# A new order for the tail between attention and experts: scores before outputs, weights turned later

## What was changed

In the tail TensorE turns tile 6's queries and keys and the last key's part of tile 7 between the outputs of the last two sequences; VectorE divides the shares of the first five tiles inside the loop's last step. ScalarE keeps tile 7's keys after three of the four blocks of tile 6's spreading, and TensorE makes tile 7's scores ahead of tile 6's self attention outputs. Dispatch 0 stands ahead of tile 7's output projection, the positions of tile 7 ahead of dispatch 4, and ScalarE keeps the inputs of tiles 0 and 1 earlier in its list. The combine weights of tiles 2 and 3 are turned in the experts' first steps instead of before the last dispatches, and those of tiles 4 to 7 one step later each. VectorE keeps the lower part of tile 5's inputs in place of ScalarE.

```diff
 # TensorE
         outputs(B - 2, (B - 2) % 4, -1)
-        outputs(B - 1, (B - 1) % 4, -1)
         turn_qk(y_)
         turn_last(z)
+        outputs(B - 1, (B - 1) % 4, -1)
         scores(y_)
...
         turn_qk(z)
+        scores(z)
         self_outputs(y_)
-        scores(z)
         project_out(y_)
...
         turn_router(y_)
+        dispatch(0)
         project_out(z)
         logits(y_)
-        dispatch(0)
         dispatch(1)
...
         dispatch(3)
+        positions(z, TT)
         dispatch(4)
-        positions(z, TT)
         turn_weights_of(0)
-        turn_weights_of(1)
         dispatch(z)
         dispatch(y_ - 1)
         dispatch(y_)
-        pe.wait_ge(sm["r_x_kept"], TT + 1)
+        pe.wait_ge(sm["r_x_kept"], TT)
+        pe.wait_ge(sm["r_slot"], PLACE + 5)
...
         up(*place(1))
-        turn_weights_of(2)
+        turn_weights_of(1)
         for m in range(ALL):
             up(*place(m + 2))
             down(*place(m))
-            if m == 0:
-                turn_weights_of(3)
+            if m < 2:
+                turn_weights_of(m + 2)
 # ScalarE
-        def spread_probs(t, blocks=2):
+        def spread_probs(t, first=0, end=2, last_of=2):
...
-            for b in range(blocks):
+            for b in range(first, end):
...
-            last.then_inc(sm["b_pT_act"], 1)
+            if end == last_of:
+                last.then_inc(sm["b_pT_act"], 1)
...
-            for src, dst in zip(inputs_of(t), (XT_hi, XT_lo) if t != order[-1] else (XT_hi,)):
+            for src, dst in zip(inputs_of(t), (XT_hi, XT_lo) if t not in order[-2:] else (XT_hi,)):
...
-        spread_probs(y_, BT)
+        spread_probs(y_, 0, BT - 1, BT)
         keep_self_keys(z)
+        spread_probs(y_, BT - 1, BT, BT)
         keep_self_values(z)
...
         measure(2)
+        weigh(2)
         split_self(z)
         keep_router(y_)
-        weigh(2)
+        keep_inputs(0)
         measure(3)
         keep_logits(y_)
         weigh(3)
         early_exp(EARLY, z)
+        keep_inputs(1)
         measure(4)
         keep_router(z)
         weigh(4)
-        keep_inputs(0)
         router_exp(z)
-        keep_inputs(1)
         keep_inputs(2)
         keep_inputs(3)
-        keep_inputs(4)
-        split(0, 0)
         measure(y_ - 1)
         weigh(y_ - 1)
+        keep_inputs(4)
         keep_weights_of(0)
-        keep_weights_of(1)
+        split(0, 0)
         keep_inputs(z)
...
-            if m == 0:
-                keep_weights_of(2)
-            elif m == 2:
-                keep_weights_of(3)
+            if m in (0, 2, 4):
+                keep_weights_of(m // 2 + 1)
 # VectorE
                 elif u == 3:
-                    if not ending:
+                    if ending:
+                        share_group(0, EARLY)
+                    else:
                         rotate(j - 1)
                     split_self(j - 2)
...
         keep_probs(B - 1, (B - 1) % 4)
-        share_group(0, EARLY)
         choose_group(0, EARLY, 0)
...
         split(0, 0)
+        keep_low_inputs(y_ - 1)
         keep_low_inputs(y_)
 # GpSimd
-        po.wait_ge(sm["r_x_kept"], TT + 1)
+        po.wait_ge(sm["r_x_kept"], TT)
```

More of the change, by code:

```diff
@@ L1844, in keep_low_inputs @@
             ve.tensor_copy(XT_lo[:, :, :, t * CAP:(t + 1) * CAP],
-                           inputs_of(t)[1].rearrange("p (k e c) -> p k e c", k=KH, e=E)).then_inc(sm["r_x_kept"], 1)
+                           inputs_of(t)[1].rearrange("p (k e c) -> p k e c", k=KH, e=E)).then_inc(sm["r_slot"], 1)
         def add_rotated(t):
@@ L2105, in _ @@
         power(z, "c")
+        keep_normed(z)
         add_weights(3)
-        keep_normed(z)
         add_weights(4)
         add_weights(y_ - 1)
-        po.wait_ge(sm["r_x_kept"], TT + 1)
+        po.wait_ge(sm["r_x_kept"], TT)
         po.sem_inc(sm["split_pool"], 1)
```

## The program it belongs to

```python
x = x + cross_attention(layernorm(x), ctx)      # 16 heads of 16; K, V from 32 x 257 context rows
x = x + self_attention(layernorm(x))            # rotary, causal, 32 keys per sequence
g = layernorm(x).reshape(8, 128, 256)           # 8 groups of 128 tokens
raw = softmax(g @ router_w)                     # the best and second best of 8 experts
dispatch, combine = gating_top2(raw, C=32)      # place by running count, dropped beyond 32
inputs = einsum('GSEC,GSM->EGCM', dispatch, g)
hidden = gelu(inputs @ w0) * (inputs @ w1)      # 256 -> 1368, for each expert
x = x + einsum('EGCM,GSEC->GSM', hidden @ wo, combine)
```

## Where the time went without the edit

| what | before |
| --- | --- |
| time, median of 3 runs | 534.96 us (532.11 to 535.01) |
| the profiled execution's own time, and its span | 532.29 us, 530.3 us |
| TensorE busy | 488.2 us (92%) |
| VectorE, ScalarE, GpSimd busy | 389.2, 336.6, 269.9 us |
| TensorE busy in 280 to 330 us | 5.50, 7.25, 6.95, 7.93, 5.86 of each 10 us |
| granted TensorE clock in the same five stretches | 0.98, 0.84, 0.50, 0.50, 0.64 |
| first matmul of the experts | 329.03 us |

### Its profile

How to read it: one execution, slowest core, us unless ns; L and a number is a source line. 1 busy time by engine, 2 the same in 40 slices (tenths; PEclk the granted TensorE clock), 3 DMA queues, 4 the chain that set the end, 5 groups by cost and what they waited for, 6 DMA issues and landing times.

```text
span 530.3 us, 18300 instructions
## 1 busy us (share of the span) xinstructions
PE 488.2 (92%) x6633; PEld 449.2 (85%) x6633; DVE 389.2 (73%) x962; ACT 336.6 (63%) x865; POOL 269.9 (51%) x363
## 2 busy tenths in 40 slices
PE   1899999999999999999996686999999999999996
PEld 0778888888888898888885466999999999999995
DVE  2546455676666667586687856999999999999973
ACT  1448776666777577576672778756666676666651
POOL 4136245335444354534532462866676766767650
PEclk9979999999999999999999756999999999999999
DMA  6612111212111011110007100466466646557202
GB/s 168 205 46 54 52 43 24 53 42 54 23 50 40 20 50 39 32 40 2 3 4 263 58 0 2 124 197 200 141 218 192 183 146 200 153 170 235 82 1 79
DMA packets 58125, 48.91 MB, mean 92 GB/s; under 512 B 20942, under 2 KB 49744, under 8 KB 58064
## 3 DMA queue, kind: packets, MB, share of 16 engines
q1 hardware_dynamic: 58064, 48.09, 30.9%
HBM read 46.86 MB, written 1.08 MB: 90 GB/s over the span
## 4 chain that ended last, share of the span: by engine, by line
PE 84%; ACT 5%; issue 4%; DVE 3%; DMA 2%; SPq 1%; ACTq 0%; DVEq 0%; POOL 0%
PE bank L225 21%; PE bank L227 19%; PE bank L226 19%; PE bank L638 6%; PE bank L614 4%; PE bank L662 4%; PE bank L571 2%; PE bank L800 2%; DMA w_raw<-in_L_xattn_Wk 2%; ACT PTd L1223 1%; PE bank L1034 1%; ACT Pr L1104 1%; PE bank L762 1%; PE bank L773 1%; PE bank L923 1%
## 5 line engine op out<-in xcount | busy, mean ns | idle before, releaser
L225 PE MATMUL bank<-XT_lo,W_hi 128*128 128x256 f32 (+1 forms) x352 | 99.5, 283 | 1.0 <-DVE XT_lo L1844 1.0
L226 PE MATMUL bank<-XT_hi,W_lo 128*128 128x256 f32 (+1 forms) x352 | 99.0, 281 | 0.0
L227 PE MATMUL bank<-XT_hi,W_hi 128*128 128x256 f32 (+1 forms) x352 | 98.8, 281 | 0.0
L2122 POOL TENSOR_TENSOR W_lo<-raw,W_hi 128x256 fp32r<-128x256 f32 (+1 forms) x88 | 89.2, 1014 | 7.1
L2016 POOL TENSOR_TENSOR Pr<-Pr 128x1024 f32<-128x1024 f32 x31 | 58.9, 1899 | 46.3 <-DVE Pr L1491 45.6
L1104 ACT ACTIVATE Pr<-Sc,nmax 128x257 f32<-128x257 f32 x128 | 63.8, 501 | 20.8 <-DVE nmax L1482 20.8
L1482 DVE CUSTOM_DVE_ANT_0 Sc<-bank,mask_add 128x257 f32<-128x257 f32 x128 | 47.0, 423 | 40.8 <-PE bank L614 18.0
L1945 DVE TENSOR_TENSOR hid_lo<-hid,hid_hi 128x256 fp32r<-128x256 f32 (+1 forms) x88 | 73.0, 829 | 1.5 <-ACT hid_hi L1387 1.5
L1913 DVE TENSOR_TENSOR W_lo<-raw,W_hi 128x512 fp32r<-128x512 f32 (+1 forms) x88 | 68.8, 783 | 5.2 <-ACT W_hi L1299 1.5
L2120 POOL CAST W_hi<-raw 128x256 fp32r<-128x256 f32 (+1 forms) x88 | 40.9, 465 | 52.0 <-PE bank L227 35.4
L225 PEld LDWEIGHTS bank<-XT_lo,W_hi 128*128 128x128 f32 (+1 forms) x352 | 65.4, 186 | 1.2 <-issue 1.2
(11 more groups left out here) (248 smaller groups left out, 1351.7 us busy)
## 6 DMA issues: line engine op xcount, KB each, us to landing
raw<-in_L_ffn_w_kernel SPq DMA_DIRECT2D x32, 512.0 KB, 4.6
ctx_raw<-in_ctx SPq DMA_DIRECT2D x32, 256.0 KB, 2.8
raw<-in_L_ffn_wo_kernel SPq DMA_DIRECT2D x16, 512.0 KB, 5.7
raw<-in_L_ffn_w_kernel SPq DMA_DIRECT2D x16, 344.0 KB
last_prob<-Pr SPq DMA_DIRECT2D x128, 1.0 KB
raw<-in_L_ffn_wo_kernel SPq DMA_DIRECT2D x8, 256.0 KB
x_sb<-in_x SPq DMA_DIRECT2D x4, 256.0 KB, 6.2
VL_all<-vl_rows SPq DMA_DIRECT2D x8, 128.0 KB
```

The costliest lines, as they stand in the source:

```text
L225: pe.matmul(dst, a_hi, b_lo, start=first, stop=False)
L226: pe.matmul(dst, a_lo, b_hi, start=False, stop=False)
L227: return pe.matmul(dst, a_hi, b_hi, start=False, stop=last)
L2122: po.tensor_tensor(W2_lo[0:w, m % RW, :], raw2[0:w, t, :], f(W2_hi[0:w, m % RW, :]), ALU.subtract)\
```

## Measured

Run time went up by 0.59%.

| what | before | after |
| --- | --- | --- |
| time, median of 8 runs | 534.29 us (532.11 to 536.22) | 537.04 us (534.72 to 539.20) |
| ratio to before, 95% interval | | 1.0059 [1.0030, 1.0087] |
| the profiled execution's own time, and its span | 532.29 us, 530.3 us | 538.91 us, 536.9 us |
| first matmul of the experts | 329.03 us | 332.80 us |

The kernel is slower by 0.59%, about 3.2 us of 534.3. The two profiled executions differ by 6.6 us of span, which is more than the change: 1.97 us of it lie ahead of the tail's first step, where TensorE's list is the same. The executions of one kernel differ by as much: beside the experiments the kernel before ran 56 times more, at 531.21 to 537.96 us. So times in the tail are counted here from the loop's end, the start of TensorE's last turning of probabilities (L638), at 277.76 before and at 279.73 after.

A forecast was written before the change was run, and what follows sets the result against it. The change was taken to act on a latency chain of some 50 us in the tail, with TensorE full once the experts start. Terms -0.75 - 2.2 + 1.7 + 0.6 + 0.5 = -0.15 gave 534.2 us, 8 in 10 between 531.5 and 536.8.

The forecast's parts named there:

- Its two gains: In the tail: the chain starts about 0.75 us earlier, and its end comes 2.2 us earlier.
- an earlier start of the tail: Tile 6's queries and keys no longer stand behind the last key's outputs, so the chain starts about 0.75 us earlier.
- an earlier end: Tile 7's dispatch: some 1.5 us earlier without the weight turning, about 0.7 more by earlier positions; 2.2 in the sum.
- Its largest loss: Tile 7's scores: VectorE still splits tile 6's outputs before scaling them; 1.9 us, about 0.2 given back, net loss 1.7.
- the forecast's other terms: All but the order's loss: gains of 0.75 and 2.2 us, losses of 0.6 (dispatch 0) and 0.5 (one turning more).
- the division of shares, moved ahead: At the tail's start: moving it ahead keeps VectorE free for the chain's start, about 0.75 us earlier.
- The earlier positions: At the tail's end, positions placed earlier in the list give about 0.7 us more.
- The dispatch, forecast 1.5 earlier: Behind tile 7's dispatch mask: with TensorE's turning of weights gone from there, the dispatch starts some 1.5 us earlier.
- Dispatch 0 ahead of tile 7's projection: Two pairs of matmuls, one taking 0.77 us, stand in a gap of 0.43 before that projection: 0.6 us lost.
- One turning more in the experts: One more weight turning falls into the experts' full TensorE: about 0.5 us lost.
- The slower way out that the prediction named: Longer wait before tile 7's scores drops the clock to 0.50 earlier; outputs and projections take twice as long: about 537.5 us.
- the sum of -0.15 us: All forecast gains and losses together, nothing that the spread of earlier runs (532.11 to 535.01 us) lets one see.

## Looking back

### Why the prediction was wrong

The forecast was 534.2 us, no change that one could see; the kernel became 0.59% slower. Its two gains failed: an earlier start of the tail (0.75 us forecast, nothing gained) and an earlier end (2.2 forecast, 0.82 in the trace). Its largest loss came as forecast, and that loss is the main cause of the 0.59%.

The main cause: TensorE's list was turned round so that tile 7's scores come ahead of tile 6's outputs, but VectorE's list still has the split of tile 6's outputs ahead of the scaling of tile 7's scores. The scores were done at 300.04 us and the scaling began at 301.87, when outputs, upper part and lower part of tile 6 had passed. From the turning of tile 7's queries and keys to the scaling it took 4.80 us in place of 3.28. In all four traces with the new TensorE order and VectorE's old list the stage took 4.80 to 5.98 us, in the four others 3.16 to 3.29. With this part alone the old kernel became 1.0035 times as slow [1.0007, 1.0063]; with it taken back the changed kernel fell from 1.0059 to 1.0022 [1.0003, 1.0041]. Both put some 1.9 to 2.0 us of the 3.2 on it, with an interval of 0.4 to 3.4 us by the first.

VectorE takes its instructions as they stand in its list, and the rows show it: the scaling, ready 1.8 us earlier, waited for the split. The Trainium skill says the same on its page "PSUM — Partial Sum Buffer", section "Engine vs sequencer instructions", where the queues of VectorE and ScalarE are first in, first out; the trace agrees.

ScalarE's list matters in the same way. When VectorE's split was put behind the scaling and TensorE's new order kept, the scaling came 1.51 us earlier, but the exponentials behind it only 0.43, since two steps of tile 0's weights stood ahead of them in ScalarE's list. The kernel took 1.0034 [1.0012, 1.0056].

The runs show by themselves that the gains failed. With the old order back the changed kernel was still slower than the old one, by about 1.2 us, where the forecast's other terms add up to a gain of 1.85. And with the turning of the weights moved alone, for which the forecast has 1.0 us less, the old kernel took 1.0012 times as long [0.9993, 1.0031].

Point by point:

- **The loss of 1.7 us by the order** was forecast with this mechanism, and the trace has 1.52, in other executions up to 2.7. The step held.
- **The start, forecast 0.75 us earlier because tile 6's queries and keys are turned ahead of the last outputs**, failed: the scaling of tile 6's scores came 0.46 later from the loop's end. The prediction said that the division of shares, moved ahead, keeps VectorE free. It stands ahead of the split of tile 5's outputs there, from 279.74 to 280.71; that split came at 280.74, and TensorE waited 0.49 for it before the outputs. So the scores began only 0.35 earlier, and then they halted after 55 of 64 matmuls for 0.88 us. The rows name no releaser, but the trace's DMA records have a transfer of 16 KB on the instruction queue (q8) that started at 283.06 and took 0.94; the last nine matmuls began 1.54 behind its end. In all eight traces such a transfer ends 1.3 to 1.6 us ahead of these nine, in the old kernel's at 281.62, early enough that nothing halted. The timing points to TensorE waiting for its own instructions; no run tested it. The last nine began 5.35 to 5.68 us behind the loop's end with the old start and 5.56 to 6.59 with the new one, so the earlier start of the scores was worth nothing.
- **The end, forecast 2.2 us earlier**, was mis-sized: from tile 7's logits to the first expert matmul it gained 0.82. The earlier positions gave 0.63 of 0.7. But the way from there to the dispatch mask grew by 0.42, a term that the sum didn't have: the sum of tile 7's weights took 0.85 us in place of 0.42 on VectorE, as GpSimd was adding tile 5's weights just then, from 326.65 to 327.37; before it did so at 323.54, when tile 7's mask was all but done. ScalarE, which makes what GpSimd adds, now has tile 5's weights ahead of tile 4's inputs. The sum took 0.85 in all five traces where GpSimd's addition starts just ahead of it, and 0.42 to 0.43 in the three where it starts behind. The Trainium skill, on its page "SBUF — State Buffer", section "SBUF: two separate sides", says that a VectorE operation with two inputs in SBUF and a GpSimd operation that reads SBUF lock each other out of a shared port; these rows agree. The dispatch, forecast 1.5 earlier behind the mask with the turning of weights gone from there, began 1.0 earlier: it had followed the mask's end by only 1.2 before (323.60 to 324.82). And the last dispatches gave back 0.4 at the lower clock.
- **Dispatch 0 ahead of tile 7's projection**, forecast to cost 0.6, cost about 0.2: the projection began 3.20 us behind the start of tile 7's outputs in place of 2.98. **GpSimd's new order**, which neither the diff nor the prediction has, lies in the same stage: VectorE's norm of tile 7 took 0.81 us beside GpSimd's addition of tile 3's weights in the three traces with the old order and 0.41 in the five with the new. What this is worth by itself was not run. **One turning more in the experts**, forecast at 0.5, is the 0.49 from there to the end of the span, the same in every trace that has it (0.47 to 0.49) but one, where the clock rose only behind that turning (0.83), and 0.03 to 0.11 in the two changed kernels with the turning in its old place.
- **The slower way out that the prediction named**, a clock that falls earlier so that outputs and projections take twice as long, about 537.5 us, gave a time near the measured 537.04, but by chance: outputs at the lower clock were seen in one trace (1.94 us in place of 1.08), and the loss is there without them.

So the sum of -0.15 us missed mainly by its two gains: 1.2 us too much at the start and 1.4 at the end, by one trace of each kernel, together 2.6, where the runs lie 3.3 us above the forecast.

What stays open is the clock of the experts' first steps. They took 2.92 us at the upper level in the old kernel's one trace, 2.93 with the order alone, and 4.72 to 5.26 in the six other traces, at the lower level for all or most of the way. Moving the turning alone gave 1.0012 [0.9993, 1.0031], putting it back won nothing, and filling 1.92 us of TensorE's idle time ahead of them changed nothing. In those six the clock rose once already between 310 and 320 us (mean 0.67 to 0.84) and fell again; in the two others it was 0.50 there throughout. With the turning moved alone it had parted from the old kernel's where the instructions are still the same. The granted clock of whole executions shows the same spread within one kernel: in 56 of the old kernel it lies between 0.955 and 0.968, and the six at 0.955 took 537.1 us on the average, the nineteen at 0.965 533.1. Over its executions the mean is 0.961 for the old kernel, 0.958 for the changed one, 0.956 with the order alone and 0.964 with the order taken back. So a part of the order's 1.9 us may come by the clock, and the remaining 1.2 us shows no lower clock; neither was separated.

### What to carry to other kernels

When two steps change places in one engine's list, look in the list of every engine that serves both: an in-order engine that keeps the old order turns the step in front into the one that waits, here for 1.5 us. Follow it to the next engine too: with VectorE's list put right, ScalarE's let only 0.43 of that through. A piece of work moved into an apparent gap is moved ahead of something; the division of shares came ahead of a split that TensorE was waiting for. And in a tail of 50 us count a gain only after following it to the next engine's wait: two of these gains, 2.95 us together, came to 0.36.

### What the runs showed of the hardware

- A run of 64 small matmuls right behind the loop halted after the 55th in seven of eight traces, for 0.40 to 1.66 us, with "issue" as the only releaser. In all eight the rest began 1.3 to 1.6 us behind the end of a 16 KB transfer on an instruction queue, which points to instructions that came late; a run that would show it was not made.
- Two kernels with the same instructions in the same order up to 320 us had granted clocks of 0.50 and 1.00 in the same 2 us (300 to 302, and 314 to 316). With mean clocks of 0.955 to 0.968 in executions of one kernel, and times from 531.21 to 537.96 us, one trace of each kernel is too little to put 2.3 us of it on a change.
- Beside a GpSimd operation that had just begun, two VectorE operations of 128 by 256 elements took 0.85 and 0.81 us in place of 0.42 and 0.41, and in all eight traces the longer time goes with such an operation and the shorter with none.
